# State-space stage: TensorE's list in a new order, silu at step 4, two PSUM banks for rows of B and two for decays

## The diff under test

Rows of B get two PSUM banks (`bB[0]`, `bB[1]`, used in turn) and the decays two instead of three. GpSimd makes the input of pair 2 instead of pair 3. TensorE's list is written anew: which rows of B, convolutions and sums stand at which step, and in which order. ScalarE has silu at step 4 (before 3) and the copy of `dbc` at step 6 (before 5). VectorE has `positive` ahead of `drive` at step 10.

```diff
-POOL_PAIRS = ((3, 7), (3, 7), (7,), (3, 7))
+POOL_PAIRS = ((2, 7), (2, 7), (7,), (2, 7))
-DAS = 3
+DAS = 2
...
-        bB = pb("bB")
+        bB = [pb(f"bB{j}") for j in range(2)]
...
-        CONV_PE, Z_PE, D_PE, OUT_PE, XPROJ_PE, DT_PE, EP_PE, EQ_PE = 0, 2, 3, 4, 4, 6, 12, 12
-        SPREAD_PE = {**{2 * kk - 2: kk for kk in range(1, NPAIR)}, 14: NPAIR}
-        XC_ACT, DBC_ACT, EXP_ACT, ONE_ACT, LN_ACT = 3, 5, 7, 9, 11
+        DT_PE, EP_PE, EQ_PE, CONV_PE = 6, 12, 12, 15
+        SPREAD_PE = {6: 4, 8: 5, 10: 6}
+        XC_ACT, DBC_ACT, EXP_ACT, ONE_ACT, LN_ACT = 4, 6, 7, 9, 11
...
-        TOTAL = [[], [(1, NS - 2), (1, NS - 1)], [], [(0, 0), (0, 1)], [], [(0, 2), (0, 3)]] + [
-            [(0, t - 2)] for t in range(6, NS)]
+        TOTAL = {5: (2, 3), **{t: (t - 2,) for t in range(6, 13)}, 14: (11,)}
...
-                need(pe, dbx_ready, by_dve(i, rel, kk))
-                mm(bB[:, :], k["sel"][:, kk, :], dbc[rel % 2][:, :], start=True, stop=True).then_inc(B_ready, 1)
+                need(pe, dbx_ready, by_dve(i, rel, kk) - 1)
+                mm(bB[turn(rel, kk)][:, :], k["sel"][:, kk, :], dbc[rel % 2][:, :], start=True, stop=True).then_inc(B_ready, 1)
...
-                    kk = SPREAD_PE.get(s, -1)
-                    if 0 <= kk < NPAIR:
-                        spread(i, ch, kk)
-                    if after and s == CONV_PE:
-                        for m in range(NM):
-                            conv(i, ch + 1, m)
-                    if after and s == Z_PE:
-                        gate(i, ch + 1)
-                    if s == D_PE:
+                    if s == 0:
+                        if before:
+                            total(g - 1, 12)
+                        spread(i, ch, 1)
+                        if before:
+                            total(g - 1, 13)
+                        if after:
+                            conv(i, ch + 1, 1)
+                    elif s == 1:
+                        if before:
+                            total(g - 1, 14)
+                        spread(i, ch, 2)
+                        if before:
+                            total(g - 1, 15)
+                    elif s == 3:
                         skip_term(g, ch % 2)
+                        total(g, 0)
+                        if after:
+                            gate(i, ch + 1)
+                        spread(i, ch, 3)
+                    elif s == 4:
+                        if after:
+                            xproj(i, ch + 1)
+                        total(g, 1)
+                        if before:
+                            out(g - 1, i, ch - 1)
+                    if after and s == DT_PE:
+                        step_size(i, ch + 1)
+                    if s in SPREAD_PE:
+                        spread(i, ch, SPREAD_PE[s])
+                    if after and s == EP_PE:
+                        spread(i, ch + 1, 0)
                     if s == EP_PE:
                         extra_P(i, ch, first, last)
                     if s == EQ_PE:
                         extra_Q(i, ch, first, last)
-                    for back, t in TOTAL[s]:
-                        if before or not back:
-                            total(g - back, t)
-                    if kk >= NPAIR and after:
-                        if kk == NPAIR:
-                            pe.wait_ge(P_free, p_no("xproj", i, ch + 1) + 1)
-                        spread(i, ch + 1, kk - NPAIR)
-                    if before and s == OUT_PE:
-                        out(g - 1, i, ch - 1)
-                    if after and s == XPROJ_PE:
-                        xproj(i, ch + 1)
-                    if after and s == DT_PE:
-                        step_size(i, ch + 1)
+                    for t in TOTAL.get(s, ()):
+                        total(g, t)
+                    if s == CONV_PE and not (last and ch >= CH - 2):
+                        conv(i, ch + 2, 0)
...
+                    if after and s == REL_DVE:
+                        positive(g + 1)
                     if s % 2 == 0 and s < NS - 2 and s // 2 + 1 not in POOL_PAIRS[ch % KT]:
                         drive(s // 2 + 1, i, ch, g)
...
-                    if after and s == REL_DVE:
-                        positive(g + 1)
```

More of the change, by code:

```diff
@@ L637, in _ @@
             spread(0, 0, 0)
+            conv(0, 1, 0)
             bodies(pe, body)
-            for s in range(2):
-                total(NG - 1, NS - 2 + s)
+            for s in range(12, NS):
+                total(NG - 1, s)
             LAST = BODIES - 1
@@ L830, in drive @@
                    u2[rel % 2][:, :, :, :].rearrange("p f m t -> p (f m) t"),
-                   bB[:, :].unsqueeze(1).broadcast_to([P, 2 * NM, T]), ALU.mult).then_inc(dbx_ready, 1)
+                   bB[turn(rel, kk)][:, :].unsqueeze(1).broadcast_to([P, 2 * NM, T]), ALU.mult).then_inc(dbx_ready, 1)
             def scans(n, s, i, ch, at):
```

## The program it belongs to

```python
xz = jnp.einsum('bld,ed->ble', x, in_proj_w); xi, z = jnp.split(xz, 2, axis=-1)
xc = silu(causal_conv(xi, conv_w) + conv_b)             # 4 taps
dbc = jnp.einsum('bld,ed->ble', xc, x_proj_w)           # dt, B (16), C (16)
dt = softplus(jnp.einsum('blr,er->ble', dt, dt_proj_w) + dt_proj_b)
def step(h, inp):
    dA = jnp.exp(dt_t[:, :, None] * A)
    h = dA * h + (dt_t * x_t)[:, :, None] * B_t[:, None, :]
    return (h, jnp.einsum('bds,bs->bd', h, C_t))
y = (ys + xc * D_param) * silu(z)
return jnp.einsum('bld,od->blo', y, out_proj_w)
```

## The kernel as it stood

| what | value |
|---|---|
| time, median of 3 (lowest to highest) | 11,094.35 us (11,092.95 to 11,097.48) |
| the profiled execution: its time, its span | 11,096.79 us, 11,095.0 us |
| busy over the span: TensorE, VectorE, ScalarE, GpSimd | 82%, 84%, 56%, 71% |
| 4,000 to 4,430 us (state-space stage), busy: TensorE, VectorE, ScalarE, GpSimd | 345.0, 388.4, 279.6, 378.2 us of 430 |
| granted TensorE clock there | 0.88 of full speed |

### Profiler output for the unedited kernel

One profiled execution on the slowest core, in us unless ns is written; L12 is line 12 of the kernel. 1 busy time (PEld: TensorE's weight loads), 2 busy tenths in 40 slices (PEclk: granted clock), 3 DMA queues, 4 the chain that ended last, 5 costly groups with the idle time before them and its releaser, 6 DMA issues. The chain is left out here.

```text
span 11095.0 us, 120103 instructions
## 1 busy us (share of the span) xinstructions
PE 9091.6 (82%) x28388; PEld 3665.2 (33%) x28388; DVE 9307.1 (84%) x8366; ACT 6206.5 (56%) x8875; POOL 7879.2 (71%) x4310
## 2 busy tenths in 40 slices
PE   3788788787878888888888887888868999999997
PEld 1222222222222222222222222222225655655654
DVE  5899998999999898989899898999965777777775
ACT  2666666666666666666666666666643333333332
POOL 2888888888888888888888888888862333333332
PEclk8889898898988888888898898988889999999998
DMA  5333333333333333333333333333331011011010
GB/s 165 75 92 88 85 90 85 93 90 89 87 85 96 83 92 86 86 94 87 93 84 86 93 84 89 87 85 95 84 91 26 25 29 29 25 29 29 25 29 20
DMA packets 495717, 826.77 MB, mean 75 GB/s; under 512 B 72568, under 2 KB 210976, under 8 KB 492704
## 3 DMA queue, kind: packets, MB, share of 16 engines
q1 hardware_dynamic: 494880, 817.61, 28.6%
HBM read 470.26 MB, written 75.50 MB: 49 GB/s over the span
## 5 line engine op out<-in xcount | busy, mean ns | idle before, releaser
L994 POOL TENSOR_TENSOR hc<-h,cq 128x1024 f32<-128x1024 f32 x2048 | 4808.9, 2362 | 880.2 <-DVE h L850 858.8
L850 DVE TENSOR_TENSOR_SCAN h<-dA,state,dbx 128x512 f32<-128x512 f32 x3200 | 3857.6, 1261 | 193.1 <-ACT dA L734 151.2
L734 ACT ACTIVATE dA<-dt,A 128x512 f32<-128x512 f32 x4096 | 2750.0, 682 | 1839.8 <-DVE h L850 1788.7
L593 PE MATMUL yp<-hc,both 128*64 128x512 f32 x8192 | 2320.7, 671 | 732.1 <-POOL hc L994 732.0
L829 DVE TENSOR_TENSOR dbx<-u,bB 128x2048 f32<-128x2048 f32 x800 | 1813.4, 2267 | 527.8 <-PE bB L583 514.3
L593 PEld LDWEIGHTS yp<-hc,both 128*64 128x64 f32 x8192 | 480.4, 144 | 2386.7 <-POOL hc L994 1327.4
L583 PE MATMUL bB<-dbc,sel 128*128 128x512 f32 x1600 | 1039.3, 736 | 279.3 <-DVE dbx L829 232.5
L850 DVE TENSOR_TENSOR_SCAN h<-dA,state,dbp 128x512 f32<-128x512 f32 x896 | 1096.4, 1265 | 56.6 <-POOL dbp L984 41.5
L984 POOL TENSOR_TENSOR dbp<-u,bq 128x1024 f32<-128x1024 f32 x448 | 1058.0, 2362 | 26.7 <-DMA bq<-cd 17.1
L1945 POOL TENSOR_TENSOR a_X<-a_X,a_qn 128x512 f32<-128x512 f32 x128 | 208.0, 1656 | 881.5 <-PE a_bc L1319 758.6
L1955 POOL TENSOR_TENSOR a_half<-a_l 128x256 f32<-128x256 f32 x256 | 188.4, 736 | 861.0 <-DVE a_l L1816 861.0
(11 more groups left out here) (246 smaller groups left out, 14072.0 us busy)
## 6 DMA issues: line engine op xcount, KB each, us to landing
cq<-cd SPq DMA_DIRECT2D x1024, 256.0 KB, 3.9
dt<-dt SPq DMA_DIRECT2D x1024, 128.0 KB, 2.3
u<-u SPq DMA_DIRECT2D x1024, 128.0 KB, 2.3
bq<-cd SPq DMA_DIRECT2D x448, 128.0 KB, 3.8
xs<-in_x_dram SPq DMA_DIRECT2D x16, 2048.0 KB, 7.9
xn<-in_x_dram SPq DMA_DIRECT2D x32, 1024.0 KB, 5.5
xr<-in_x_dram SPq DMA_DIRECT2D x32, 1024.0 KB, 6.6
x<-xr SPq DMA_DIRECT2D x32, 1024.0 KB, 5.6
```

The costliest lines, as they stand in the source:

```text
L593: ins = mm(yp[m * HALF:(m + 1) * HALF, s % 2, :], k["both"][:, :], hc[s % HR][:, m, :], start=False, stop=(s >= NS - 2))
L734: A(dA[dA_bank(s, m)][:, :], dt2[q][:, s % 2, m, :], ACT.Exp, scale=k["A"][:, s % 2 * NM + m, s // 2:s // 2 + 1]).then_inc(dA_ready, 1)
L850: nc.vector.tensor_tensor_scan(h[s % HR][:, m, :], dA[dA_bank(s, m)][:, :], src[:, f, m, :], start, ALU.mult, ALU.add).then_inc(scan_done, 1)
L994: tt(hc[s % HR][:, :, :], h[s % HR][:, :, :], cq[part % 2][:, kk % CPAIRS, :].unsqueeze(1).broadcast_to([P, NM, T]), ALU.mult).then_inc(hc ...
```

## Forecast, written ahead of the run

VectorE was taken to set the pace in the state-space stage, about 63.3 us per chunk. Minus 5.4 plus 7.3 made about 1.9 us more per chunk, about 240 us over 128 chunks: 11,320 us, 8 in 10 between 11,080 and 11,480.

## Measured

New time over old: 1.0261, so slower.

With the change the kernel takes 11,386.04 us (median of 4, 11,377.92 to 11,389.88) against 11,095.37 us before (now the median of 4 runs): 2.6% slower, ratio 1.0261, 95% interval 1.0245 to 1.0277. That is 291 us, or 2.3 us in each of the 128 chunks. The profiled execution took 11,389.88 us; its span was 11,388.2 us, with a granted TensorE clock of 0.904 over the whole (0.907 before).

What follows compares the result with a forecast made beforehand.

Steps and rivals of the forecast that it cites:

- the waits of rows of B and decays: VectorE's idle time per chunk: 4.1 us for rows of B and 1.3 us for decays, counted as minus 5.4 us.
- a new wait of 3.8 us at step 4: VectorE's wait for pair 3's row, queued behind the z products: ready at 6.3 us, wanted at 2.45 us.
- 2.5 us at step 6: VectorE's wait for pair 4's row, behind the step-size products: ready near 4.9 us, wanted at 2.45 us.
- perhaps 1 us for layer-norm work with fewer decay banks: Fewer decay banks beside the layer norms' work on ScalarE: perhaps 1 us more per chunk.
- The sum: Whole kernel: minus 5.4 plus 7.3, about 1.9 us more per chunk, about 240 us slower over 128 chunks.
- The way to the other side: Step-6 wait and half the step-4 wait don't appear: 2.5 us per chunk won, about 10,780 us; chance of faster 0.2.

## Afterwards

### Why the prediction was right, and where its sum was off

The main cause of the 291 us is the lost third decay bank. A chunk of 512 tokens has 16 steps, each with two decays by ScalarE and two scans over them by VectorE; for each pair of steps TensorE spreads a row of B and VectorE multiplies it in (`drive`). ScalarE leaves the decays for about 7 us once per chunk, for silu with a table load on either side and the z products (of TensorE) in between; the decay banks filled ahead are all that VectorE can scan meanwhile. Exchanging the banks alone (two for decays, two for rows of B, everything else as before) made the kernel 277 us slower, VectorE's wait for the decay behind silu growing from 1.16 to 3.36 us per chunk; giving the changed kernel its third decay bank back, and one bank for rows of B, made it 242 us faster. Omitting silu's table loads won 180 us with two decay banks and 42 us with three; this supports the cause without isolating it, since those two kernels differ in TensorE's list too, and in the second another wait took back most of the gain.

The rest of the change (TensorE's new list, silu's step, GpSimd's pair) cost 53 us under the old banks. It removed waits of about 5.2 us per chunk and brought others: with three decay banks VectorE still waited 3.09 us at step 4 and 1.36 us at step 6 for rows of B. One row's place in that list is a cost nearly as large as the bank's: with the row for pair 4 moved ahead of the step-size products, the changed kernel took 229 us less. Three decay banks and this row ahead together were not run.

Part of the bank's cost most likely went by a way that the prediction did not have. With the banks exchanged alone, TensorE stood 3.2 us ahead of the z products instead of 0.85 us, because silu came later, and the four products then took 3.4 us per chunk instead of 2.2 us, at a granted clock of 0.63 on average instead of 0.98. In the changed kernel this is small: 2.4 us, at 0.90.

- **Forecast: the waits of rows of B and decays, 5.4 us per chunk, go nearly altogether.** They went where they stood: 2.91 us at the first `drive` of a chunk (VectorE's product with a row of B), 1.10 us at that of pair 2 (which GpSimd now makes in three chunks of four), 1.16 us at the scan behind silu. But the prediction credited the second row bank and the earlier place of the next chunk's first row together, and the bank had little part in it: with the new list and one bank for rows the first `drive`'s wait stayed away, with the old list and two banks it stayed at 3.18 us.
- **Forecast: a new wait of 3.8 us at step 4, because the row for pair 3 queues behind the z products.** The size was right: 3.95 us, plus 0.39 us for the decay after it. The reason given was one of two that run side by side, and they end nearly together, so that the size came out partly by luck: with that row moved ahead of the z products the kernel took 11,361.49 us, 25 us less, and the scan behind waited 3.44 us for its decay instead. With three decay banks and the row behind the z products the wait was still 3.09 us.
- **Forecast: 2.5 us at step 6, because the row for pair 4 stands behind the step-size products.** The mechanism was right, the term too large: 1.47 us. The row came as late as reckoned: in one chunk of the trace after it ended at 4,085.63, 5.0 us after the scans of step 5 (about 4,080.7), against 4.9 reckoned. But VectorE wanted it later than 2.45 us, since its list has the out projection's sum, 0.72 to 0.75 us, between the scans of steps 5 and 6, which the sum left out. With that row moved ahead alone the kernel took 11,157.54 us, 229 us less: this one is a cost of TensorE's order and of nothing else.
- **Forecast: perhaps 1 us for layer-norm work with fewer decay banks.** This was too small and partly another thing: all waits beside those named above grew from 1.0 to 3.0 us per chunk. What appeared beside the two waits was 0.75 us at the first `drive` for the doubled inputs, 0.68 us at pair 1's row, 0.39 us for the decay of step 5 and about half a us in smaller pieces. Nothing was run to show why the doubled inputs come late; it may be that the earlier wait at the first `drive` had covered it.
- **The sum.** 1.9 us per chunk and 240 us were forecast, 2.29 us and 291 us came. Two mis-sized terms nearly cancelled: the wait at step 6, about 1 us too large, and the small waits, about 1 us too small; that the sum came so near is luck in that part. The way to the other side, ScalarE and TensorE running further ahead than reckoned, did not happen: with two banks ScalarE can't run ahead of the scans by more than two decays.

The parts nearly add up: banks alone 277 us; list, silu's step and GpSimd's pairs with the old banks 53 us (11,144.02 us against 11,091.06 us); both together 291 us and not 330 us. No run shows why; waits at step 4 that overlap would fit it, and so would the z products, slower with the banks exchanged alone (3.4 us per chunk) than with the whole change (2.4 us).

### What to carry to other kernels

Judge the depth of a ring of buffers by the longest absence of the engine that fills it, not by its steady turn: with two decay banks nearly every ordinary step still ran without a wait for its decay, and with one absence of 7 us per chunk the lost bank cost 242 to 277 us. Ask too what the engine behind will do when it has to stand: here TensorE's products came slower after its wait. A wait on one engine may hide an equal one on another: before moving what the profile names, look up when the next thing that VectorE needs is ready; here 3.15 us of wait per chunk were moved away and 0.2 us were won. And when a buffer and an order are changed together, run each alone; here the second bank for rows of B was credited with a wait of 2.91 us per chunk that went without it and stayed with it.

### What the runs showed of the hardware

TensorE's clock fell behind a wait for silu. The windows view of the kernel after, around one silu that begins at 4,069.78 us (start and end, length, then busy time and count of TensorE, its weight loads, VectorE, ScalarE and GpSimd, granted clock, DMA share, GB/s):

```profile
4070.00:4073.00 3.00, 1.19 (x3) 0.67 (x4) 1.25 (x2) 2.33 (x3) 3.00 (x3) 1.00 0.00 0
4073.00:4077.20 4.20, 4.20 (x7) 1.65 (x6) 1.18 (x1) 2.86 (x4) 1.75 (x1) 0.59 0.51 125
4077.20:4084.00 6.80, 6.80 (x22) 2.08 (x21) 6.44 (x6) 3.49 (x7) 2.37 (x1) 1.00 0.04 11
```

TensorE was busy for 1.19 of 3.00 us, and in the 4.2 us behind that the granted clock was 0.59 on average, so mostly at the lower of its two levels, 1.2 GHz, before it came back to 2.4 GHz (1.00). In that stretch the second z product took 1.50 us where one in the trace before took 1.02, and the row of B 1.91 us where one took 1.12. In this chunk the wait at step 4 was 4.77 us, against 3.51 us in the next: behind its wait for silu TensorE was also slower with the row.

With the banks alone exchanged this happened in most chunks: over the four z products the mean granted clock was below 0.7 in 85 of 107 chunks, where TensorE had stood 3.6 us ahead of them on average, and 1.00 in 21, where it had stood 1.6 us. The z products of one chunk of that kernel (start us, duration us), and the windows view of 3 us from the start of the second pair:

```profile
4054.79 1.17 PE L496 MATMUL bP<-xn,w_z 128*128 128x512 f32 x2 [3.28 <-ACT xc L687]
...
4055.76 1.91 PE L496 MATMUL bQ<-xn,w_z 128*128 128x512 f32 x2
```

```profile
4056.00:4059.00 3.00, 3.00 (x4) 1.09 (x4) 1.68 (x2) 1.28 (x3) 1.96 (x2) 0.50 0.00 0
```

The second pair took 1.91 us at 0.50, the level of 1.2 GHz, where one in the trace before took 1.02 us.
